# A recommendation tower: the X2 product matrix G in two 64-row halves, its operands laid out by DMA, and its use moved into the next step

### What is the reference?

```python
def _cin_layer(X0, Xi, W, b):
    H = W.shape[0]
    F0_, Fi = (X0.shape[1], Xi.shape[1])
    Wr = W.reshape(H, F0_, Fi)
    return jnp.einsum('hjk,bjd,bkd->bhd', Wr, X0, Xi) + b[None, :, None]
X0 = embedded_features
Xi = X0
for W, b in Ws:                      # three layers, H = 128 each
    Xi = _cin_layer(X0, Xi, W, b)
    res.append(Xi.sum(axis=2))       # the sum over d
z = jnp.concatenate(res, axis=1)
...
h = jnp.concatenate([z, dense_ctx], axis=1)
h = jnp.maximum(h @ W_top1 + b_top1, 0.0)     # 400 -> 512
h = jnp.maximum(h @ W_top2 + b_top2, 0.0)     # 512 -> 256
y = h @ W_top3
```

### What does the change do?

- G: K goes from 128 to 64 rows. Rows 0 to 63 hold one half of the samples of a chunk, rows 64 to 127 the other; each of 16 groups has two multiplications of 4 samples x 40 columns, one per half, into one PSUM bank per half. Up to three groups fill a bank (six rounds); ScalarE copies a round in two instructions (12 a step, 480 or 320 columns, in place of 16 with 320).
- `blocks` holds all 16 groups; it is zeroed once. X0 is copied with d outermost (`e_cur`), written to a DRAM scratch and read back into the diagonal places by 8 DMAs per chunk, with 39 numbers (156 bytes) in each piece. The `xb` transposes, their ScalarE copies and the GpSimd products go away.
- In step c, G, z2 and the MLP of chunk c-1 all run: G in slices 2 to 5, 8 and 9, z2 in 10 to 12, the MLP in 12 to 15. One step follows the last one with layer 1, instead of two.
- Each write of X2 is two DMAs (one per half). SyncE's loop over chunks is unrolled in the program.

```diff
-    SAMPLES_PER_G = P // D
-    G_GROUPS = P // SAMPLES_PER_G
+    U_HALVES = 2
+    U_ROWS = P // U_HALVES
+    SAMPLES_PER_G = U_ROWS // D
+    G_GROUPS = U_ROWS // SAMPLES_PER_G
     GCOLS = FIELDS + 1
+    G_COLS = SAMPLES_PER_G * GCOLS
+    G_OF = [range(0, 3), range(3, 6), range(6, 9), range(9, 12), range(12, 14), range(14, 16)]
+    G_ROUNDS = len(G_OF)
...
+    G_SLICES, G_AT = (2, 3, 4, 5, 8, 9), (5, 7, 9)
     TWO_AT = (6, 9)
-    Z2_SLICES, Z2_FROM, Z2_AT_ONCE = (0, 1, 2), 4, 2
-    XB_SLICES, XB_AT = (0, 1), 6
-    DENSE_SLICE = 2
-    H1_SLICE, H1_AT = 3, (6, 7, 8, 9)
-    H2_SLICE = 4
-    Y_SLICE, Y_AT = 5, 7
+    Z2_SLICES, Z2_FROM, Z2_AT_ONCE = (10, 11, 12), 4, 2
+    DENSE_SLICE = 12
+    H1_SLICE, H1_AT = 13, (6, 7, 8, 9)
+    H2_SLICE = 14
+    Y_SLICE, Y_AT = 15, 7
...
-    X2_LAST_AFTER = 9
+    X2_LAST_AFTER, X0_AFTER, BLOCKS_AFTER = 9, 11, 4
...
+                def x0_write():
+
+                    after(sp, e_cur_ready, c + 1)
+                    after(sp, blocks_in, 16 * U_HALVES * SAMPLES_PER_G * c)
+                    sp.dma_start(x0_dram, e_cur).then_inc(x0_out, 16)
+
+                def blocks_back():
+
+                    after(sp, x0_out, 16 * (c + 1))
+                    after(sp, g_ps, U_HALVES * G_GROUPS * c)
+                    for u in range(U_HALVES):
+                        for v in range(SAMPLES_PER_G):
+                            b = U_ROWS * u + G_GROUPS * v
+                            sp.dma_start(
+                                blocks[U_ROWS * u + v:U_ROWS * (u + 1):SAMPLES_PER_G, :, v, 0:FIELDS],
+                                x0_dram[b:b + G_GROUPS, :, :].rearrange("g d f -> d g f")).then_inc(blocks_in, 16)
...
-                    if previous and BLOCK_FIRST <= d < BLOCK_FIRST + G_GROUPS // 2:
-                        for i in range(2):
-                            make_block(2 * (d - BLOCK_FIRST) + i)
...
                 def evacuate_g(chunk, r):
 
-                    for g in (r, r + 1):
-                        after(act, g_ps, G_GROUPS * chunk + g + 1)
-                        after(act, y_ps, chunk)
+                    groups = slice(G_OF[r].start, G_OF[r].stop)
+                    after(act, g_ps, U_HALVES * (G_GROUPS * chunk + groups.stop))
+                    after(act, y_ps, chunk)
+                    for u in range(U_HALVES):
+                        to = g_t[:, :, U_ROWS * u:U_ROWS * (u + 1)].rearrange("p j (v g) -> p j v g", g=G_GROUPS)
                         nc.scalar.activation(
-                            g_t[:, :, g::G_GROUPS],
-                            side[:, g % 2, 0:SAMPLES_PER_G * GCOLS].rearrange("p (b j) -> p j b", j=GCOLS),
+                            to[:, :, :, groups],
+                            side[:, u, 0:G_COLS * len(G_OF[r])].rearrange("p (g v j) -> p j v g", j=GCOLS,
+                                                                       v=SAMPLES_PER_G),
                             ACT.Copy).then_inc(g_ready, 1)
...
-                    if previous and G_FIRST <= d and g in TWO_AT:
-                        r = 2 * (d - G_FIRST) + TWO_AT.index(g)
-                        if r == 0:
...
+                    if previous and d in G_SLICES and g in G_AT[:len(G_OF[G_SLICES.index(d)])]:
+                        r, i = G_SLICES.index(d), G_AT.index(g)
+                        if r == 0 and i == 0:
+                            after(pe, x0t_ready, 4 * (c + 1) if layer1 else 0)
                             after(pe, h2_ready, c - 1)
                             after(pe, y_ready, c - 1)
                             after(pe, x2_in, 16 * c)
-                        n = G_GROUPS * (c - 1) + r
-                        after(pe, block_made, n + 1)
-                        if r >= 2:
-                            after(pe, g_ready, n - 1)
-                        nc.tensor.matmul(side[:, r % 2, 0:SAMPLES_PER_G * GCOLS], x2_r[:, r, :],
-                                         blocks[:, r % BLOCK_SLOTS, :, :].rearrange("p b j -> p (b j)"),
-                                         start=True, stop=True).then_inc(g_ps, 1)
+                            after(pe, blocks_in, 16 * U_HALVES * SAMPLES_PER_G * c)
+                            pe.wait_ge(own_made, 3)
+                        if r and i == 0:
+                            after(pe, g_ready, U_HALVES * (G_ROUNDS * (c - 1) + r))
+                            if following and G_SLICES[r] > X0T_SLICES[-1] >= G_SLICES[r - 1]:
+                                after(pe, x0t_ready, 4 * (c + 2))
+                        n = G_OF[r][i]
+                        for u in range(U_HALVES):
+                            p = slice(U_ROWS * u, U_ROWS * (u + 1))
+                            nc.tensor.matmul(side[:, u, G_COLS * i:G_COLS * (i + 1)], x2_r[p, n, :],
+                                             blocks[p, n, :, :].rearrange("p v j -> p (v j)"),
+                                             start=True, stop=True).then_inc(g_ps, 1)
```

More of the change, by code:

```diff
@@ L159, in build_tower @@
         x2_r = sb("x2_r", [P, G_GROUPS, H])
-        xb = [sb(f"xb{i}", [P, G_GROUPS, FIELDS]) for i in range(2)]
-        blocks = sb("blocks", [P, BLOCK_SLOTS, SAMPLES_PER_G, GCOLS])
+        blocks = sb("blocks", [P, G_GROUPS, SAMPLES_PER_G, GCOLS])
         g_t = sb("g_t", [P, GCOLS, P])
@@ L243, in after, with steps @@
                 eng.wait_ge(semaphore, count)
[L245 to L255, removed]
+        def steps(eng, step, unrolled=False):
+            step(-1, 1, layer1=False, following=True, previous=False, earlier=False, gathers=True)
+            step(0, 0, layer1=True, following=True, previous=False, earlier=False, gathers=True)
+            step(1, 1, layer1=True, following=True, previous=True, earlier=False, gathers=True)
+            if unrolled:
+                for c in range(2, CHUNKS - 2):
+                    step(c, c % 2, layer1=True, following=True, previous=True, earlier=True, gathers=True)
+            else:
+                with eng.Fori(2, CHUNKS - 3, 2) as c:
+                    step(c, 0, layer1=True, following=True, previous=True, earlier=True, gathers=True)
+                    step(c + 1, 1, layer1=True, following=True, previous=True, earlier=True, gathers=True)
+            step(CHUNKS - 2, 0, layer1=True, following=True, previous=True, earlier=True, gathers=False)
+            step(CHUNKS - 1, 1, layer1=True, following=False, previous=True, earlier=True, gathers=False)
+            step(CHUNKS, 0, layer1=False, following=False, previous=True, earlier=True, gathers=False)
         def halves(c, layer1, following):
@@ L283, in _, with step @@
             sp.dma_start(w12_raw, W2).then_inc(w2_in, 16)
-            def step(c, odd, layer1, following, previous, mlp, gathers):
+            def step(c, odd, layer1, following, previous, earlier, gathers):
                 def pair_tile(chunk, i):
@@ L345, in step @@
                             x2_write(c, X2_WRITES[i])
+                        if layer1 and i == BLOCKS_AFTER:
+                            blocks_back()
                     rep(c + 1, 1)
@@ L350, in step @@
                         x2_write(c, q)
-            steps(sp, step)
+                        if q == 1:
+                            blocks_back()
+            steps(sp, step, unrolled=True)
             for c0, c1 in ((0, CHUNKS - 1), (CHUNKS - 1, CHUNKS)):
@@ L358, in _ @@
             for i in range(2):
[L359 removed]
+                sp.wait_ge(x2_out[i], 64 * CHUNKS)
+            sp.wait_ge(x0_out, 16 * CHUNKS)
         @block.gpsimd
@@ L485, in move_x0 @@
                         after(act, dve_unit, summed(c, 0, 0))
-                        nc.scalar.activation(e_cur[:, :, :], e_mid[:, 0:FIELDS, :], ACT.Copy).then_inc(e_cur_ready, 1)
+                        after(act, x0_out, 16 * c)
+                        nc.scalar.activation(e_cur, e_mid[:, 0:FIELDS, :].rearrange("p f d -> p d f"),
+                                             ACT.Copy).then_inc(e_cur_ready, 1)
                 def pair_upper(d):
@@ L500, in evacuate_g, with evacuate_y @@
                 def evacuate_g(chunk, r):
[L502 to L504 removed]
+                    groups = slice(G_OF[r].start, G_OF[r].stop)
[3 more added lines that the diff above has]
+                        to = g_t[:, :, U_ROWS * u:U_ROWS * (u + 1)].rearrange("p j (v g) -> p j v g", g=G_GROUPS)
                         nc.scalar.activation(
[L506 to L507 removed]
+                            to[:, :, :, groups],
+                            side[:, u, 0:G_COLS * len(G_OF[r])].rearrange("p (g v j) -> p j v g", j=GCOLS,
+                                                                       v=SAMPLES_PER_G),
                             ACT.Copy).then_inc(g_ready, 1)
+                def evacuate_y(chunk):
+                    after(act, y_ps, chunk + 1)
+                    nc.scalar.activation(y_sb[:, bass.ds(chunk, 1)], side[:, 1, 0:1], ACT.Copy).then_inc(y_ready, 1)
                 def side_work(d):
@@ L520, in side_work @@
```

(94 more changed lines are left out.)

73 lines of the change are left out of this document (32 added, 41 removed).

### Where does the old version spend its time?

The page is one execution under the profiler, slowest core; times in us unless marked ns, Lnnn a source line. Parts: engine busy times, 40 slices in busy tenths (PEclk is TensorE's granted clock), DMA queues, the critical chain, the costliest instruction groups (busy, mean ns, idle before and its releaser), DMA issues.

```text
span 1473.6 us, 23612 instructions
## 1 busy us (share of the span) xinstructions
PE 1332.5 (90%) x6157; PEld 1065.0 (72%) x6157; DVE 1080.3 (73%) x2678; ACT 1075.8 (73%) x3372; POOL 891.8 (61%) x663
## 2 busy tenths in 40 slices
PE   3289998999999999998989999999999999998986
PEld 3157776777788777887778777887778787876764
DVE  3058888888767887678766888679876888679930
ACT  2238787878867887688867888678876899677932
POOL 6758567767766688656766587666776266340111
PEclk8559999999999999999999999999999999999988
DMA  6242222222231222303231222312232122210010
GB/s 208 57 105 52 49 62 70 78 45 62 70 78 32 63 56 57 83 17 75 65 83 38 50 59 60 82 29 68 51 92 51 34 60 69 76 30 8 8 37 0
DMA packets 53451, 87.27 MB, mean 59 GB/s; under 512 B 15136, under 2 KB 37152, under 8 KB 52032
## 3 DMA queue, kind: packets, MB, share of 16 engines
q1 hardware_dynamic: 43172, 82.64, 20.9%
q0 software_dynamic: 9984, 2.58, 2.2%
q10 hardware_dynamic: 156, 0.48, 0.1%
HBM read 18.47 MB, written 8.39 MB: 18 GB/s over the span
## 4 chain that ended last, share of the span: by engine, by line
PE 47%; POOL 18%; DVE 14%; issue 13%; DMA 3%; ACT 3%; SPq 1%; ACTq 0%; POOLq 0%; DVEq 0%
PE ring L924 10%; PE ring L926 9%; PE ring L925 9%; POOL pairs L396 6%; DVE terms L751 6%; DVE x_s L706 6%; POOL e_in L364 5%; PE side L822 5%; POOL pairs_lo L407 5%; PE l_ps L809 3%; PE side L848 2%; PE l_ps L811 2%; PE l_ps L810 2%; POOL blocks L418 2%; DMA x_rep<-x_t 2%
## 5 line engine op out<-in xcount | busy, mean ns | idle before, releaser
L594 ACT ACTIVATE terms<-ring,e_both 128x128 f32<-128x128 f32 x2944 | 841.3, 394 | 269.5 <-PE ring L926 255.9
L751 DVE SCALAR_TENSOR_TENSOR terms<-ring,e_both,terms 128x128 f32<-128x128 f32 x1792 | 507.8, 343 | 179.9 <-PE ring L926 179.7
L924 PE MATMUL ring<-w_hi,x_hi 128*128 128x512 f32 (+1 forms) x1280 | 552.2, 431 | 55.5 <-DVE terms L751 43.1
L926 PE MATMUL ring<-w_hi,x_lo 128*128 128x512 f32 (+1 forms) x1280 | 503.0, 393 | 0.0
L925 PE MATMUL ring<-w_lo,x_hi 128*128 128x512 f32 (+1 forms) x1280 | 500.6, 391 | 0.0
L706 DVE TENSOR_REDUCE x_s<-terms 128x32 f32<-128x800 f32 x512 | 488.8, 976 | 0.2
L364 POOL DMA_INDIRECT e_in<-in_tbl,idx x312 | 304.9, 977 | 88.7 <-issue 78.4
L407 POOL TENSOR_TENSOR pairs_lo<-pairs,pairs_hi 117x1024 fp32r<-117x1024 f32 (+1 forms) x104 | 250.1, 2405 | 178.4 <-ACT pairs_hi L497 164.1
L924 PEld LDWEIGHTS ring<-w_hi,x_hi 128*128 128x128 f32 x1280 | 244.3, 191 | 146.3 <-DVE terms L751 72.8
L396 POOL TENSOR_TENSOR pairs<-x_rep,pairs 117x1024 f32<-117x1024 f32 (+1 forms) x104 | 250.0, 2404 | 107.8 <-DMA pairs<-x_t 107.8
L926 PEld LDWEIGHTS ring<-w_hi,x_lo 128*128 128x128 f32 x1280 | 242.9, 190 | 51.0
(11 more groups left out here) (64 smaller groups left out, 634.4 us busy)
## 6 DMA issues: line engine op xcount, KB each, us to landing
pairs<-x_t SPq DMA_DIRECT2D x312, 156.0 KB
x_scratch<-x_s SPq DMA_DIRECT2D x32, 256.0 KB, 2.7
x_r<-x_scratch SPq DMA_DIRECT2D x8, 1024.0 KB, 6.2
x_rep<-x_t SPq DMA_DIRECT2D x45, 156.0 KB
g_t<-in_L_rec_W SPq DMA_DIRECT2D x2, 2496.0 KB, 10.2
e_in<-in_tbl,idx POOLq DMA_INDIRECT x312
x_r<-x_t SPq DMA_DIRECT2D x8, 156.0 KB
wtop<-in_W_top SPq DMA_DIRECT2D x1, 768.0 KB
```

The costliest lines, as they stand in the source:

```text
L594: last = nc.scalar.activation(term(d, ACT_BEFORE[d][g] + i), twos(ring[:, (GROUPS * d + g) % RING, i * H:(i + 1) * H]), ACT.Copy, scale=e_ ...
L751: nc.vector.scalar_tensor_tensor(out=acc, in0=y, scalar=e_of[:, j, d:d + 1], in1=acc, op0=ALU.mult, op1=ALU.add).then_inc(dve_unit, 1)
L924: nc.tensor.matmul(acc, x1_hi[:, x], w1_hi[:, w], start=True, stop=False)
L926: nc.tensor.matmul(acc, x1_lo[:, x], w1_hi[:, w], start=False, stop=True).then_inc(y_group, 1)
```

### How long did it take before?

| what | value |
|---|---|
| time, median of 3 runs | 1473.77 us |
| time of the profiled execution | 1475.46 us |
| its span | 1473.6 us |
| granted TensorE clock, mean | 0.964 |
| busy TensorE / VectorE / ScalarE / GpSimd | 1332.5 / 1080.3 / 1075.8 / 891.8 us |
| busy TensorE from 500 to 1100 us | 571.4 us |
| ring multiplications (L924 to L926), issue to issue, 512 columns | 0.23 us |
| GpSimd `blocks` products (L418), 128 of them | 90.9 us |
| ScalarE copies of G (L505), 128 of them | 84.8 us, 773 ns each |
| read of X2 from DRAM (L321), issue to landing | 6.2 us |
| DMA | 53451 packets, 87.27 MB |
| last ring multiplication issued | near 1406 us |

### What was predicted before the run?

The prediction took TensorE, busy for 90% of the span, to bound the kernel. Its terms, -15 - 18 - 5 + 13 - 4 + 10 = -19 us, gave 1455 us, with 8 times in 10 between 1432 and 1480.

### Faster or slower?

The kernel now needs 0.81% more time.

| | before | after |
|---|---|---|
| median time | 1473.77 us (9 runs, 1471.47 to 1475.28) | 1485.65 us (10 runs, 1481.84 to 1490.29) |
| profiled execution / its span | 1475.46 / 1473.6 us | 1481.81 / 1480.0 us |
| busy TensorE | 1332.5 us | 1322.8 us |
| DMA packets | 53451 | 72518 |

The ratio is 1.0081, with a 95% interval of 1.0066 to 1.0095: the change made the kernel slower by about 0.8%. The profiled execution of the changed kernel is as short as its shortest runs, so the two traces account for 6.4 us of the 11.9 us between the medians.

What follows compares the result with a forecast made beforehand.

Steps and rivals of the forecast that it cites:

- step 1: The MLP of chunk 0 enters the step whose X2 reads come 156.1 us apart; it grows by about 13 us.
- the split of G: G multiplications in two 64-row halves, somewhat better than even odds of running side by side: at most 30 us won, 18 counted.
- the end: After the last X2 read: one MLP goes, G starts 8 us earlier but takes about 20 us; 4 us won.
- TensorE as the bound: Where the change acts, TensorE is busy for 90% of the span, so TensorE work is what counts.
- The relief of GpSimd: GpSimd loses 16 block products a step, relieving pair products that TensorE sometimes waits for: about 5 us won.
- The premise that GpSimd waits mostly for TensorE: Where the change acts, GpSimd, like ScalarE and VectorE, spends its idle time mostly waiting for TensorE; no size given.
- The transposes: Removing 16 small X0 transposes per chunk from TensorE saves 2.1 us a step, about 15 us over eight steps.
- The stalls for larger copies: TensorE stalls where a G round waits for the two larger ScalarE copies: about 1.5 us a step, 10 us added.
- The added DMAs: The DMA traffic that the change adds stays hidden; no time was counted for it.

### Why was the prediction wrong?

Forecast were 1455 us and a faster kernel; measured were 1485.65 us.

**The main cause of the loss.** The MLP of chunk 0 moved into step 1, which had no room, and the split of G, which should have more than paid for it, cost time itself. With most of that MLP left out, step 1 was as long as in the kernel before (156.35 us in place of 166.8), and the changed kernel took 1473.2 us, 12.4 us less; this loss was forecast, at 13 us. What turned the forecast gain into a loss is the split: with K=128 in the same places, and all the rest of the change kept, the kernel took 1477.93 us, 7.7 us less. The rest of the change, forecast at 1 us won (-15 - 5 + 13 - 4 + 10), so lost about 4 us by the medians and 2.4 us by the traces: between the kernel before and that run, step 1 grew by 9.3 us, steps 2 to 6 shrank by 5.3 us, step 7 grew by 1.4 us and the end shrank by 2.9 us. The two parts were undone one at a time, never together.

**The failed step: the split of G.** The prediction asked only whether the two halves run side by side, gave that better than even odds, and counted 18 us won. Against 7.7 us lost, this term alone is 25.7 of the 30.7 us between forecast and measurement. The halves do run side by side: issued together, each further group costs 0.27 us, half of the 0.54 us of a pair with K=128. But each change between 128-row and 64-row products stops TensorE. A single group between ring products costs 0.68 us: its first load comes 0.36 us after the last 128-row load, and 0.17 us are idle ahead of the next 128-row load. Sixteen single groups a step are 16 x 0.14 = 2.2 us more of TensorE, where 2.6 us less had been counted; the slices with G are 1.4 us longer for it (60.3 us a step, 58.9 with K=128, both at the full granted clock). The Trainium skill states just this in "TensorEngine Tiling (Array Packing)", section "Key Properties": changing the tiling mode, not just the tile, drains TensorE. The traces agree: ahead of the weight loads of G between 130 and 1405 us stand 31.7 us of idle time that no engine explains, and 0.6 us with K=128. The stop is paid per spell of 64-row products, not per product: in the end of the kernel, where a round's 12 products are issued together, the split does pay, with 2.0 us a round against 3.5 with K=128, at a granted clock of 0.50.

**TensorE as the bound.** The prediction converted every microsecond of TensorE work into time. Where z2 and the MLP run, that was nearly right: leaving most of both out of step 1 made TensorE busy for 11.9 us less there and the step 10.5 us shorter. In the slices with G it is not: with a round's groups issued together TensorE saved 0.83 us per round of three, and the kernel took 1492.79 us, longer still, while TensorE's wait for VectorE rose from 23.1 to 39.0 us between 500 and 1100 us. That the two engines pace each other there through the ring of four banks is read from these waits, not shown by a run of its own. The relief of GpSimd (5 us counted) is not seen in the time either: TensorE's wait for GpSimd's pair products fell from 9.0 to 1.2 us over the run, and its wait for VectorE rose from 43.1 to 56.0 us. The premise that GpSimd waits mostly for TensorE was also off: before, its `blocks` products waited 171.1 us for TensorE, its pair products 164.1 us for ScalarE and 107.8 us for DMAs.

**The transposes** (15 us counted; 2.1 us a step over eight steps are 17 us) brought about half of that by two readings. Slices 0 and 1 of step 1, where they stood, take 20.85 us in the trace before and 18.38 us after, but the granted clock was 0.92 there before and 1.00 after. In the traces of two runs that only add idle products to the last step, and had a clock of 0.91 in these slices, they take 19.85 and 19.89 us, so about 1.0 us is left for the transposes. Steps 2 to 6 agree: with K=128 they are 5.3 us shorter than before, 1.1 us a step. With the split only 1.4 us of this is left.

**Step 1** was sized at 13 us more and measured 10.7 us. **Step 7** was not considered: it grew by 4.4 us. With K=128 it took 149.3 us in place of 152.2, so 3.0 us of that are the 64-row form; the rest may come from G having left the slices that hold no layer 0, which is argued from the schedule alone.

**The end** was sized at 4 us less and measured 4.8 us less. The reading of the waits was right: the MLP that went away had hidden the way of X2 through DRAM, and leaving that MLP out of the kernel before brought 8.9 us of its 21.0 us. That the number is so close is luck: counted from the last read of X2, G started 10.5 us earlier (8 counted), took 2.0 us longer (4.4 counted), and z2 and the MLP behind it took 3.7 us longer, which was not counted. What the prediction missed is the clock: TensorE stood still for 13.9 us there, its granted clock fell to 0.50 meanwhile, and all of the last G ran at that level. With idle products through the wait and between the rounds the changed kernel took 1477.52 us, and its end 46.5 us in place of 54.8.

**The stalls for larger copies** (10 us counted) are nearly absent in the middle: TensorE's products of G wait 0.8 us for ScalarE's copies from 500 to 1100 us; 6.0 of the 7.8 us that it waits for these copies in the whole run lie in the end. That forecast, the one for the transposes and the one for GpSimd were off in opposite directions and largely cancel. The added DMAs stayed hidden as forecast: with K=128 and the same DMAs, only 0.6 us of idle time that no engine explains stand ahead of the weight loads of G from 130 to 1405 us.

**What the two traces do not show.** They differ by 6.4 us, the medians by 11.9 us. Most of the rest is the clock: the traced execution of the changed kernel was among the shortest, with a granted clock of 1.00 from 174 to 345 us. In the traces of the two runs that only add idle products to the last step it was 0.97 there, and the last read of X2 is issued at 1429.61 and 1430.01 us in place of 1425.24 us. Why the clock fell in one execution and not in another is open.

### What carries over to other kernels?

Before moving work out of a tail, ask what it hides there: the tail gives back only what exceeds the hidden wait, less what a lower clock takes after it, and the step that receives the work pays nearly in full if it has no room. A few 64-row products dropped singly between 128-row products can lose more to the stops than they win by running side by side; compare issue to issue around one of them, not durations. And where one engine already waits for another through a short ring, time saved on it by bundling side work can return as waiting. Before a stretch of one trace is compared with the same stretch of another, look at the granted clock of both.

### What did the hardware show that was not expected?

- Four 64-row passes between 128-row products cost 0.68 us from issue to issue, four 128-row passes with the same columns 0.54 us; twelve 64-row passes in one spell cost 1.21 us, where three times 0.54 us are 1.62.
- While TensorE did nothing for 13.9 us (1416.4 to 1430.3 us), its granted clock fell; it was 0.50 from before 1420 to 1452 us, all through the last G, in whose rounds TensorE also waits for ScalarE's copies, and 1.00 again within z2, which keeps TensorE busy. With 54 idle products in the wait the first round still ran in 1.11 us, but the next in 2.02 us; with five more behind each round the clock stayed at 1.00 to the end of z2.
